# Choosing two of eight experts: the places are compared as integers, the negated maximum comes first, and the four lanes are interleaved anew

### Which function is being tuned?

```python
# layer 1, feed-forward
gate = jax.nn.softmax(x @ Wg + bg, axis=-1)
topk_vals, topk_idx = jax.lax.top_k(gate, TOP_K)          # TOP_K = 2
onehot = jax.nn.one_hot(topk_idx, NUM_EXPERTS, dtype=gate.dtype)
gate_sparse = jnp.einsum('bsk,bske->bse', topk_vals, onehot)
gate_sparse = gate_sparse / jnp.sum(gate_sparse, axis=-1, keepdims=True)
y = jnp.einsum('bsi,eoi->bseo', x, We) + be
out = jnp.einsum('bseo,bse->bso', y, gate_sparse)

# layer 2, feed-forward: softmax over all eight, not normalised over the two; attention beside it
gate = jax.nn.softmax(x @ W_gate + b_gate, axis=-1)
top_g, top_i = jax.lax.top_k(gate, TOP_K)
combine = jnp.sum(jax.nn.one_hot(top_i, E, dtype=x.dtype) * top_g[..., None], axis=2)
expert_out = jnp.einsum('bsd,edf->bsef', x, W_experts) + b_experts
return attn_out + jnp.einsum('bsef,bse->bsf', expert_out, combine)

# layer 3, feed-forward: softmax over the two chosen, experts of 128 -> 512 -> 128 with relu
```

### What does the change do?

The cast of the two places from integer to float is gone, and the comparison with the numbers 0 to 7 reads the integers. The negation of the maximum stands ahead of the look-up of the places, and carries the semaphore for ScalarE; the step after it waits for the look-up. With `over_chosen` (layers 1 and 3) the masked exponentials are written over the exponentials. Without it (layer 2) the multiplication by the mask is folded into the last scaling. All strings of `ORDER` are others, save that the ones of GpSimd and SyncE keep their length; those of VectorE are shorter. Cut to the core:

```diff
 ORDER = {
     "gpsimd":
-        "121303201122003311111022200123102033133211200112330422001223100331132311200220023210031331323221"
+        "113032201130223011131133233221221000313021012321133022330122104110031130023323132210022001330011"
...
     "sync":
-        "444444444444444444441111222233330000121111302222333300001211113222203333000012111132222033330000"
+        "444444444444444444441111333322220000131111233330222200001311112333302222000013111123333022220000"
...
     "tensor":
-        "412120303121201033011012113121031030302130213202112120112111411423230102203201120313203120210233"
+        "411030312121302302131311313121332010332132102102101203231132101301321213212332313124302310232412"
...
     "vector":
-        "012312120301323041212403034444144441404444044444241414324141414314141411414140404444141424240404"
+        "112123301030230141240303424241414434444344444414144441214143141013112143143434034314134334342424"
...
     "scalar":
-        "444412440312120033111100303213202112111123022001132213020123031032321310202110310213042203031412"
+        "444144034121302302111331332120210102311301321223331132202112303012201301302201311231302021133030"
...
                 yield
                 self.wait(gate_taken[u])
                 yield from self.after(nc.vector.max(top, logits))
-                nc.vector.max_index(gidx[u][:, :], top, logits)
                 nc.vector.tensor_scalar(gate[u][:, 24:25], top[:, 0:1], -1.0, None, ALU.mult).then_inc(gate_max[u], 1)
-                yield
+                yield from self.after(nc.vector.max_index(gidx[u][:, :], top, logits))
 
             def gates_finish(self, u, over_chosen):
 
-                self.wait(gate_max[u])
-                ix, both = gate[u][:, 26:28], gate[u][:, 32:48]
+                self.seen.next(gate_max[u])
+                ix, both = gidx[u][:, 0:2], gate[u][:, 32:48]
                 one, two, e = gate[u][:, 32:40], gate[u][:, 40:48], gate[u][:, 48:56]
                 total, inv = gate[u][:, 28:29], gate[u][:, 29:30]
-                yield from self.after(nc.vector.tensor_copy(ix, gidx[u][:, 0:2]))
                 yield from self.after(nc.vector.tensor_tensor(
                     by_head(both, 2), by_head(field("iota8"), 2), ix[:, :, None].to_broadcast([SEQ, 2, EXPERTS]), ALU.is_equal))
                 yield from self.after(nc.vector.tensor_tensor(one, one, two, ALU.add))
                 self.wait(gate_exp[u])
-                yield from self.after(nc.vector.tensor_tensor(two, one, e, ALU.mult))
-                yield from self.after(nc.vector.tensor_reduce(total, two if over_chosen else e, AX, ALU.add))
+                if over_chosen:
+                    yield from self.after(nc.vector.tensor_tensor(e, one, e, ALU.mult))
+                yield from self.after(nc.vector.tensor_reduce(total, e, AX, ALU.add))
                 yield from self.after(nc.vector.reciprocal(inv, total))
-                yield from self.after(nc.vector.tensor_scalar(gate[u][:, 0:EXPERTS], two, inv, None, ALU.mult))
+                if over_chosen:
+                    chosen = nc.vector.tensor_scalar(gate[u][:, 0:EXPERTS], e, inv, None, ALU.mult)
+                else:
+                    chosen = nc.vector.scalar_tensor_tensor(out=gate[u][:, 0:EXPERTS], in0=e, scalar=inv, in1=one,
+                                                            op0=ALU.mult, op1=ALU.mult)
+                yield from self.after(chosen)
```

More of the change, by code:

```diff
@@ L64 @@
     "gpsimd":
-        "121303201122003311111022200123102033133211200112330422001223100331132311200220023210031331323221"
-        "010332023133012012231130312210021231311203013220102311230301021312203011211322033100122312102331"
-        "020233213300211203013320113202031102101232331021231002231031020233213302011203013302112023032110"
-        "3021233103202031302121003321320203010233230003030",
+        "113032201130223011131133233221221000313021012321133022330122104110031130023323132210022001330011"
@@ L69 @@
+        "223230301202131003321120233113030221131232300131230202111023032301130130321122331013200312201103"
+        "202131320203103021212030210332101303231122101332002132130122010312332003113120202112130230301120"
+        "3202113231202100133022130102320023020323020302300",
     "sync":
-        "444444444444444444441111222233330000121111302222333300001211113222203333000012111132222033330000"
+        "444444444444444444441111333322220000131111233330222200001311112333302222000013111123333022220000"
@@ L88 @@
-        "132103032012210220032200223223032003213213312321301333032100130231030130303033030032032103020231"
-        "031201232320012030210302122010210202012031013213111230203203203302322030030303303003030303030303"
-        "030330000",
-    "vector":
-        "012312120301323041212403034444144441404444044444241414324141414314141411414140404444141424240404"
[L93 to L119, removed]
@@ L120 @@
-    "scalar":
-        "444412440312120033111100303213202112111123022001132213020123031032321310202110310213042203031412"
[L122 to L133, removed]
@@ new lines @@
+        "411030312121302302131311313121332010332132102102101203231132101301321213212332313124302310232412"
+        "013201230201310220213013013022101302130121321313102023201132013340312031232402310113203210413211"
+        "013232001321003103020241032302130401343023103112121301221302012312001230313203230131302312103120"
+        "312312320101321320313023012301203201313201301103230230203231202333212211012031201201131023132130"
+        "123102320013131130303313012113132312021332013012321331203103223213223123032032200231012122012210"
@@ new lines @@
+        "321031210313102331320132100310321213013203013213010310013100113103101312102131302102313312312032"
+        "032131320313120313211322121313331323013201321301302102310123020323001222332303030210211201202310"
+        "121320310320132103112130321310003210231203201023231010101230123021030123032121301201203030203122"
+        "033103032020220312103012302121010321123112120121021002021201301032213101321021032120021130123321"
+        "301301202100321320301302103020131030131313031210321033321321033202312123133311323231202032302133"
@@ new lines @@
+        "130231032131020330202032102032310212230213210312032130212102013202120112102310301002103221032102"
+        "023103103120232101031021302313210321020123203210301330302033230322123100212132102101302132312132"
+        "020113123121201101110301302213203210321121302310321101012310032102113123020131021310213301310031"
+        "110031330121023201213021332312013203032323320212320232321221132123201023210223012310320201230132"
+        "012013123023021012130110320312022123021120130213201230121320120010320202002020130301033030200020"
@@ new lines @@
+        "020132132030113202312310213132020121302302310311201202312123120212202120032013310321030210113020"
+        "230030332000203003000002000220023232023230232322222303203230023023030230230203302022030303030303"
+        "033000000",
+    "vector":
+        "112123301030230141240303424241414434444344444414144441214143141013112143143434034314134334342424"
+        "341314242320420242422421421321214134141414140414142303024000000033311133133334202011121222212220"
+        "210133332222133303013000222023230010102211011311311120040404241411114434340000130343142343434343"
+        "404342041421422232323232320303112121212001121132120100003000000001110113320201333313331313112121"
+        "020222222323332313010333222323320300110000012101132113212111111112121200020110113311103313320332"
+        "303033333303030303333333302210121122222222222222221112121221330313022212303030330131111000100000"
+        "001010131013111000013031303232322303330333311111113212121212321111333313132312111131333333131222"
+        "220132300033333311112121222222331010101232000333313131122233332121202313131212321201131321212112"
+        "110303030303202222222131010103030303030333220021111333311111212020020202100102012120201111333302"
+        "020233330323102120300000033333322232012101121222102222211111331111111010010101013300131313001322"
+        "223303030303333333333330023232320030102210112202000200000212111122133332020200211333333211111010"
+        "200300101010131011122103130323230203200001212123232323232323121312122012021212131213122121100111"
+        "110100033333311300000030303030102020220101010111030303220131212122313111333333211231311113010100"
+        "111323232121211230202030302220222113131332023303311112112120101202023230102222030303030120202310"
+        "203202131232323212121333130002200000000233331122200202203231323020210330303030203121212100232111"
+        "311330313131113111111100202202002321030102012221222230300033332323232303033333333000303303101011"
+        "232323203000022220202111111202002021222123333211111020100001010101111013323230310310202202000222"
+        "232212121232121212102121212102121212313333311111110103333330303011031302020220000000001011101010"
```

(23 more changed lines are left out.)

### What did one profiled run look like?

One profiled execution on the slowest core, in us unless ns is written; L12 is line 12 of the kernel. 1 busy time (PEld: TensorE's weight loads), 2 busy tenths in 40 slices (PEclk: granted clock), 3 DMA queues, 4 the chain that ended last, 5 costly groups with the idle time before them and its releaser, 6 DMA issues.

```text
span 1570.7 us, 30450 instructions
## 1 busy us (share of the span) xinstructions
PE 1253.4 (80%) x12264; PEld 901.3 (57%) x12264; DVE 964.8 (61%) x2947; ACT 830.1 (53%) x1563; POOL 272.3 (17%) x399
## 2 busy tenths in 40 slices
PE   4788889877757878977878779878797899777868
PEld 2455555555546556844666567556564676554757
DVE  7975555656754755557675665665766655667632
ACT  1236655543466584336564764364648542746752
POOL 4122321201111211111121211111212111211110
PEclk9979999988778979988989889889899998887979
DMA  7200310052200002020410111103102020220000
GB/s 256 95 1 1 129 61 2 2 134 68 68 1 3 1 3 68 5 68 1 110 28 1 41 30 38 34 5 95 39 2 68 3 70 3 68 68 1 1 4 4
DMA packets 75126, 66.04 MB, mean 42 GB/s; under 512 B 3429, under 2 KB 71141, under 8 KB 74729
## 3 DMA queue, kind: packets, MB, share of 16 engines
q1 hardware_dynamic: 74410, 64.07, 14.4%
q10 hardware_dynamic: 576, 0.03, 0.0%
HBM read 37.84 MB, written 26.21 MB: 41 GB/s over the span
## 4 chain that ended last, share of the span: by engine, by line
PE 54%; ACT 22%; DVE 17%; issue 4%; DMA 1%; POOL 1%; SPq 1%; DVEq 0%; ACTq 0%
PE own L686 7%; PE own L695 6%; PE own L557 5%; PE core L505 5%; DVE nmax L936 5%; PE core L538 5%; ACT sx L1309 4%; PE own L678 2%; DVE x_all L1049 2%; ACT L1509 2%; PE core L518 2%; PE core L533 2%; PE core L484 2%; ACT pT L1345 2%; PE own L441 2%
## 5 line engine op out<-in xcount | busy, mean ns | idle before, releaser
L1539 POOL TENSOR_TENSOR rs<-mv,minus_half 128x1 f32<-128x1 f32 x192 | 111.1, 582 | 892.6 <-DVE mv L888 892.4
L1309 ACT ACTIVATE sx<-core 128x1024 f32<-128x1024 f32 x160 | 157.5, 1023 | 174.0 <-PE core L538 129.6
L1049 DVE SCALAR_TENSOR_TENSOR x_all<-own,gate,x_all 128x128 f32<-128x128 f32 x384 | 130.5, 347 | 111.3 <-PE own L695 80.6
L936 DVE TENSOR_REDUCE nmax<-core 128x16 f32<-128x2048 f32 x64 | 146.5, 2288 | 43.4 <-PE core L505 43.0
L686 PE MATMUL own<-xnT,later 128*128 128x128 f32 x1024 | 154.3, 299 | 23.2 <-ACT pT L1345 16.7
L557 PE MATMUL own<-sx,v 128*32 128x128 f32 x3072 | 128.5, 300 | 43.1 <-ACT sx L1309 39.5
L686 PEld LDWEIGHTS own<-xnT,later 128*128 128x128 f32 x1024 | 135.4, 206 | 46.0 <-ACT pT L1345 27.1
L1345 ACT ACTIVATE pT<-own 128x512 f32<-128x512 f32 x128 | 76.4, 598 | 112.7 <-PE own L686 112.7
L557 PEld LDWEIGHTS own<-sx,v 128*32 128x32 f32 x3072 | 82.8, 117 | 83.6 <-ACT sx L1309 53.3
L695 PE MATMUL own<-later,pT 128*128 128x128 f32 x1024 | 125.3, 281 | 4.3 <-ACT pT L1345 4.1
L505 PE MATMUL core<-kX,qk 32*128 32x256 f32 x1280 | 106.2, 450 | 28.2 <-issue 14.6
(11 more groups left out here) (270 smaller groups left out, 2472.4 us busy)
## 6 DMA issues: line engine op xcount, KB each, us to landing
sx<-shift SPq DMA_DIRECT2D x64, 256.0 KB, 4.2
shift<-sx SPq DMA_DIRECT2D x32, 384.0 KB, 4.4
shift<-pT SPq DMA_DIRECT2D x32, 384.0 KB, 4.6
later<-in_butterfly SPq DMA_DIRECT2D x18, 512.0 KB, 4.8
later<-in_later SPq DMA_DIRECT2D x1, 7207.5 KB
first<-in_first SPq DMA_DIRECT2D x1, 1069.0 KB, 5.7
out<-x_all SPq DMA_DIRECT2D x16, 64.0 KB, 1.5
later<-in_wide SPq DMA_DIRECT2D x1, 512.0 KB, 4.6
```

The source lines that it names most:

```text
L936: nc.vector.tensor_reduce(spare_columns(nmax[u]), core[:, :].rearrange("q (g p j k) -> q g p j k", g=4, p=PLANES, j=2), AX, ALU.max, negat ...
L1049: return nc.vector.scalar_tensor_tensor(out=self.x[u], in0=y, scalar=gate[u][:, e:e + 1], in1=self.x[u], op0=ALU.mult, op1=ALU.add)
L1309: nc.scalar.activation(halves_of(sx[u])[:, half], halves_of(core)[:, half], ACT.Exp, scale=HSCALE)\
L1539: nc.gpsimd.tensor_tensor(rs[u][:, 1:2], mv[u][:, 1:2], minus_half[:, :], ALU.pow).then_inc(rstd_ready[u], 1)
```

### How long did it take before?

| | before |
|---|---|
| median of 3 runs | 1572.0 us (1569.65 to 1576.4) |
| the profiled execution's own time | 1572.45 us |
| its span in the profile | 1570.7 us |
| mean granted TensorE clock | 0.885 |
| TensorE matmul (PE) busy | 1253.4 us, 80% |
| TensorE weight load (PEld) busy | 901.3 us, 57% |
| VectorE (DVE) busy | 964.8 us, 61%, 2947 instructions |
| ScalarE (ACT) busy | 830.1 us, 53% |
| GpSimd (POOL) busy | 272.3 us, 17% |

### Did it help?

Faster: a run takes 1.7% less time than it did.

| | before | after |
|---|---|---|
| median | 1570.44 us (1567.85 to 1576.4) | 1543.99 us (1538.1 to 1550.96) |
| ratio, 95% interval | | 0.983 (0.9804 to 0.9856) |
| span of the profiled execution | 1570.7 us | 1549.2 us |
| its granted TensorE clock | 0.885 | 0.888 |
| TensorE matmul busy | 1253.4 us | 1252.0 us |

The kernel became faster by 26 us, about 1.7%. In it TensorE is as busy as before, and its idle time is 20.1 us shorter.

The account below looks back on a forecast made before the run. No engine was taken as full; the interplay of four lanes on program-order engines bounds the kernel. The choice's 2 to 5 us plus 1 or 2 us for interleaving gave 1567 us, range 1553 to 1581.

Parts of the forecast that it names:

- the value of the choice: VectorE's choice of experts: 10.7 us less work, worth 1.8 us at its 17% chain share, with up to 2.8 more.
- the earlier exponential: In each choice of experts, negation ahead of the look-up frees the exponential about 0.25 us earlier; at most 2.8 us.
- the term for the interleaving: New lane order on all five queues shifts TensorE's 317 us idle: gain 1 or 2 us, spread about 10 either way.

Follow-up runs that it names:

- the new start: Kernel after, with its new sequences only until all lanes finished layer 0, then those of before with two lanes exchanged: 1580.89 us, ratio 1.0071.

### Why the forecast of a small gain was wrong

**Main cause.** The new interleaving of the lanes shortened TensorE's waiting by some 20 us: it stood idle 317 us of the profiled execution before and 297 us after, with the same busy time. "The choice" is here the choice of experts, whose change takes 64 short operations off VectorE. With the old choice in the new interleaving the kernel was already faster, 0.9924 (0.9901 to 0.9947) or 0.9901 (0.9865 to 0.9937), depending on where the 64 operations stood, and TensorE's idle time was 291 and 290 us. The changed choice in the old interleaving was worth nothing, 1.002 (0.9995 to 1.0044), with 322 us idle. Together they gave 0.983 and, measured again, 0.984. In all five traces with the new interleaving, whichever the choice, TensorE starts its 2268th of 12264 matmuls 17 to 20 us earlier than before (300 us), in the two others with the old interleaving throughout 2 us earlier; the first choice of experts stood at 292 us before.

**The second part comes with the shorter choice, and shows as clock.** Of the 23 to 26 us, the new interleaving with the old choice gives only 10 to 16 us. The other 7 to 15 us appear only with the shorter choice in the new interleaving, and it is not waiting that they save. TensorE's idle time is 6 to 9 us longer there, but its matmuls ran at a mean granted clock of 0.893, against 0.878 and 0.883. A thousandth of clock goes with 1.0 us of time in 21 runs of the kernel before. So, as an estimate, at the 0.8865 of the kernel before, every kernel with the new interleaving would take 1550 to 1555 us, whichever choice it has: the interleaving would be worth 15 to 20 us, 6 to 7 us of the measured gain would be clock, and nothing would be left for the shorter choice but what it does to the clock. That the time goes with the clock is measured. So is that the clock was lower with the 64 operations in the new interleaving: 0.877 to 0.890 in five executions, 0.889 to 0.904 in the nine without them beside it. Why, and why not in the old interleaving (0.8865 with them, 0.8871 without), was not found out.

**The clock by itself.** The clock here has two levels, 1.2 and 2.4 GHz; 0.887 means that the half level held for some 23% of the span. Stretches of the kernel before, the last six around its longest wait (432.6 to 447.0 us):

```profile
200.00:300.00 100.00, 87.82 (x879) 56.66 (x879) 53.31 (x175) 57.09 (x111) 19.65 (x39) 0.99 0.03 11
...
420.00:425.00 5.00, 4.08 (x25) 3.00 (x26) 3.62 (x8) 0.37 (x1) 1.02 (x2) 0.56 0.01 3
425.00:430.00 5.00, 3.37 (x16) 1.44 (x15) 5.00 (x5) 1.66 (x5) 1.61 (x2) 0.76 0.00 0
430.00:435.00 5.00, 1.94 (x32) 1.67 (x32) 3.74 (x4) 4.92 (x5) 3.13 (x1) 0.58 0.00 0
435.00:440.00 5.00, 0.00 (x0) 0.00 (x0) 1.05 (x1) 4.11 (x5) 0.00 (x0) 0.50 0.00 0
...
445.00:450.00 5.00, 2.96 (x32) 1.82 (x32) 2.40 (x10) 2.88 (x3) 0.00 (x0) 0.50 0.02 5
450.00:455.00 5.00, 4.93 (x75) 4.26 (x72) 3.97 (x9) 0.75 (x2) 0.00 (x0) 0.87 0.00 0
```

The columns are the stretch and its length, busy us of PE, PEld, DVE, ACT and POOL with instruction counts, then the clock. From 425 to 450 us TensorE was busy 8.27 us, and the clock was 0.57 on average. It was at the half level, 0.50, while TensorE stood and in the 5 us in which it resumed (at 447.0 us), and back at 0.87 in the 5 us after. The longest wait kept the clock down, but it isn't the only thing that did: from 420 to 425 us, before it, the clock was 0.56. The Trainium skill says in "TensorE: Matmul & The Clock Gate", section "Part 1: The HAM clock gate", that the array's clock is passed in full or by half, by how busy the engine has been lately. The trace agrees, with 0.57 there and 0.99 from 200 to 300 us, where it was busy 87.8 of 100 us.

**Right in the old interleaving only: the value of the choice.** The forecast reckoned 10.7 us of VectorE work times VectorE's 17% of the chain, 1.8 us, and up to 2.8 us for the earlier exponential. Alone in the old interleaving, the choice measured 2 us slower within an interval of -1 to +7 us, so small as forecast, and rather less: the 7.3 us taken off VectorE there turned into its waiting. In the new interleaving taking out the operations went with 7 to 15 us, more than the forecast's 5. The sum added the two terms as if each had one price, and had no room for this. Of the 2.8 us nothing shows: with the negation put behind the look-up again the changed kernel took 1543.2 us, beside 1548.1 us with it ahead.

**Wrong: the term for the interleaving.** This is the step that failed. The forecast named TensorE's 317 us of idle time, 20% of the span, as what a new order can shift, and still priced the term at 1 or 2 us with 10 us of spread either way, since the profile of before doesn't say in which direction a new order goes. Neither figure came from a row. The term measured 10 to 16 us by itself, with 20 us less idle time in the whole change, and 15 to 20 us by the estimate at an equal clock. The profile showed room for that, mostly in many small waits (28.1 us in 23 of them in front of one line alone), but no row of it gave the size or the sign. The range ended at 1553 us, 9 us above the result.

**Missing: any term for the clock.** The sum had none, although the page of before showed 0.885. By the estimate above it made 6 to 7 us.

**A story that didn't hold.** The longest wait of before, 14.5 us in which TensorE waited for exponentials that stood behind another lane's geodesic attention on ScalarE, is not in the trace of after, and looks like the cause. Moving those exponentials ahead brought nothing (0.9986, 0.996 to 1.0012): TensorE soon needed the geodesic result itself and waited 10.95 us. And from 300 to 500 us, around this wait, TensorE was busy 151.2 us before and 150.8 us after. Taking the wait out of all strings at once wasn't tried. Where the 20 us of idle time went can be told by stretches only: 8.9 us less up to 300 us, 12.8 us from 500 to 600 us, 10.7 us from 900 to 1400 us, and 5.8 and 5.9 us more from 600 to 900 us and at the end. Joining the new start to the old rest cost 1.0071 (1.0045 to 1.0097), as 19 us were lost at the seam, so which places of the new order make the gain stays open.

### What carries over to other kernels?

In a kernel whose engines run fixed interleavings of independent lanes, treat a new interleaving as the main term: its room is the idle time of the busiest engine, and its sign and size have to be measured. A few microseconds off an engine with slack have no price of their own: here 10.7 us of VectorE work were worth nothing in one order and went with 7 to 15 us in another. A wait written into one engine's program can be written into the others' too, as here, so look at what that engine would do next before counting on the wait's removal. Split every difference into idle and busy time of TensorE, and compare the granted clocks, before explaining it by the change.

### What did the runs show of the hardware?

- The same matmuls took 1231.4 us in one execution and 1270.3 us in another, at clocks of 0.904 and 0.874, in two kernels with the new interleaving that differ by a few VectorE operations in 48 places. Part of that is the single execution: the first of these kernels ran at clocks of 0.889 to 0.904 in five runs.
- In the new interleaving more VectorE work didn't go with more idle time of TensorE, 290 and 291 against 297 to 299 us, but with longer matmuls. Idle time alone would have ranked these kernels the wrong way round. That the slower matmuls fill part of the waiting is likely, and not shown.
- The comparison of an integer operand, read as it is, with a float took 174 ns in the median, as long as the one of two floats that it replaced (174 ns).
- With the new start and the old rest, the kernel was 11 us behind the one before at the place where they join. It stayed 7 to 11 us behind over the following 1240 us in the same order of work, in spite of over 200 us of idle time on TensorE in between.
